# Projections of two attention stages as three fp32r products of high and low parts

### What does this kernel compute?

```python
def _L0_attn_ref(resid, W_Q, W_K, W_V, W_out, b_out):
    q = jnp.einsum('bsd,dhe->bshe', resid, W_Q)      # 256 -> 16 x 64
    q = q.reshape(batch, seq, N_GROUPS, GROUP_SIZE, D_HEAD)
    k = jnp.einsum('bsd,dge->bsge', resid, W_K)      # 256 -> 8 x 64
    v = jnp.einsum('bsd,dge->bsge', resid, W_V)
    scores = jnp.einsum('bqgre,bkge->bgrqk', q, k) / jnp.sqrt(jnp.float32(D_HEAD))
    causal_mask = jnp.triu(jnp.ones((seq, seq), bool), k=1)
    scores = jnp.where(causal_mask, jnp.float32(-1000000.0), scores)
    probs = jax.nn.softmax(scores, axis=-1)
    z = jnp.einsum('bgrqk,bkge->bqgre', probs, v)
    z = z.reshape(batch, seq, N_HEADS, D_HEAD)
    out = jnp.einsum('bshe,ehd->bsd', z, W_out) + b_out
    return out

def _L0_xattn_ref(x, context, Wq, Wk, Wv, Wout, bout):
    q = (x @ Wq).reshape(b, n, HEADS, DIM_HEAD)       # 256 -> 8 x 64
    k = (context @ Wk).reshape(b, m, HEADS, DIM_HEAD) # 192 -> 8 x 64
    v = (context @ Wv).reshape(b, m, HEADS, DIM_HEAD)
    sim = jnp.einsum('bihd,bjhd->bhij', q, k) * SCALE
    attn = jax.nn.softmax(sim, axis=-1)
    out = jnp.einsum('bhij,bjhd->bihd', attn, v).reshape(b, n, HEADS * DIM_HEAD)
    return out @ Wout + bout

x = _layernorm(x + _L0_attn_ref(x, ...), axis=-1)
x = _layernorm(x + _L0_xattn_ref(x, ctx_768, ...), axis=-1)
```

### Which lines change?

- Weights of stages 0 and 1 are split once, when the stage begins: ScalarE writes the high part (a copy to fp32r), VectorE the low part (whole minus high), six pieces each. TensorE waits for all of them.
- The transposed tokens of a row go to the score banks 0 and 1. ScalarE copies both banks to `x_high`; VectorE then makes `x_low` by a subtraction from the same banks.
- Each item is a chain of six fp32r products, two each of high x high, low weight x high token and high weight x low token, in place of two fp32 products (four records).
- In stage 1 GpSimd splits the context (96x1024) into `c_high` and `c_low`, ahead of the row's normalisation of probabilities.
- For space, `weights_odd` shrinks from 13100 to 5392 columns, and the weights of stages 3 and 5 and some tiles of stages 3 and 5 are placed in `weights_more`, `weights_even` and elsewhere, allocated after stage 1.

```diff
+take_part = carve(nc.alloc_sbuf_tensor(f"arena_{l}_parts", [P, 10240], FP32R))
+...
+x_high, x_low = take_part(KT, T), take_part(KT, T)
+c_high, c_low = (take_part(2, T)[0:96], take_part(2, T)[0:96]) if context else (x_high, x_low)
 ...
 @block.tensor
     wait_weights(pe, l)
+    pe.wait_ge(consts_loaded, 32)
+    pe.wait_ge(weights_high, 6)
+    pe.wait_ge(weights_low, 6)
+    def tokens_item(b, first):
+        pe.wait_ge(L.tokens_loaded, 16 * (b + 1))
+        for k in range(KT):
+            if not first:
+                pe.wait_ge(L.exp_done, b * QT * heads)
+            for t in range(QT):
+                last = nc.tensor.transpose(L.S[k][:, t * P:(t + 1) * P], L.tokens[:, t, k * P:(k + 1) * P], L.ident)
+            last.then_inc(L.item_ready[k], 1)
+    def product(b, n, out, pairs, low_ready):
+        parts = [(wh, xh) for wh, wl, xh, xl in pairs] + [(wl, xh) for wh, wl, xh, xl in pairs] + [(wh, xl) for wh, wl, xh, xl in pairs]
+        e = n % 2
+        pe.wait_ge(L.item_copied[e], at(b, L.per[e], n // 2))
+        for i, (w_, x_) in enumerate(parts):
+            if i == 2 * len(pairs):
+                low_ready()
+            last = nc.tensor.matmul(out, w_, x_, start=(i == 0), stop=(i == len(parts) - 1))
+        last.then_inc(L.item_ready[e], 1)
     def project(b, first):
-        pe_transpose_tokens(nc, pe, L, b, first)
-        wait_items_copied(pe, L, b, 1)
-        if context:
-            pe.wait_ge(L.context_loaded, 16 * (b + 1))
-        for c in range(qn):
-            pe_item(nc, pe, L, b, Q0 + c, L.J[(Q0 + c) % 2], [(wq[:, k, c * P:(c + 1) * P], L.xT[:, k, :]) for k in range(KT)])
+        tokens_item(b, first)
+        if not first:
+            pe.wait_ge(L.y_added, QT * (b - 1))
+        pe.wait_ge(xh_ready, 2 * (b + 1))
+        ...
+        for c in range(qn):
+            cols = slice(c * P, (c + 1) * P)
+            product(b, Q0 + c, L.J[(Q0 + c) % 2],
+                    [(high["q"][:, k, cols], low["q"][:, k, cols], x_high[:, k, :], x_low[:, k, :]) for k in range(KT)], x_low_ready)
 ... (keys and values alike)
 def copy_items(eng, e, b):
-    copy_transposed(nc, eng, L, b, e)
+    for k in range(KT):
+        if e == 0:
+            wait_item(eng, L, b, k)
+            nc.scalar.activation(x_high[:, k, :], L.S[k], ACT.Copy).then_inc(xh_ready, 1)
+        else:
+            eng.wait_ge(xh_ready, at(b, KT, k + 1))
+            nc.vector.tensor_tensor(x_low[:, k, :], L.S[k], x_high[:, k, :].bitcast(F32), ALU.subtract).then_inc(L.item_copied[k], 1)
 @block.scalar
+    for name in ("q", "k", "v"):
+        for k in range(2):
+            nc.scalar.activation(high[name][:, k, :], whole[name][:, k, :], ACT.Copy).then_inc(weights_high, 1)
 @block.vector
+    for i, name in enumerate(("q", "k", "v")):
+        for k in range(2):
+            dve.wait_ge(weights_high, 2 * i + k + 1)
+            nc.vector.tensor_tensor(low[name][:, k, :], whole[name][:, k, :], high[name][:, k, :].bitcast(F32), ALU.subtract).then_inc(weights_low, 1)
 @block.gpsimd
+    def split_context(b):
+        pool.wait_ge(L.context_loaded, 16 * (b + 1))
+        for e in range(2):
+            pool.wait_ge(L.item_ready[e], b * L.per[e])
+        apart(pool, L.passed["pool"])
+        nc.gpsimd.tensor_scalar(c_high, L.context, 1.0, 1.0, ALU.mult, ALU.mult).then_inc(ch_ready, 1)
+        pool.wait_ge(ch_ready, b + 1)
+        apart(pool, L.passed["pool"])
+        nc.gpsimd.tensor_tensor(c_low, L.context, c_high.bitcast(F32), ALU.subtract).then_inc(cl_ready, 1)
```

More of the change, by code:

```diff
@@ L35 @@
 T_LAG, PV_LAG = 3, 4
-ARENA = 25600
+ARENA = 23300
 def at(b, per, k):
@@ L488, in psum @@
             return root.enter_context(nc.psum_tensor(name, [P, T], F32))
-        weights_odd = sbt("weights_odd", [P, 13100])
+        weights_odd = sbt("weights_odd", [P, 5392])
         consts = sbt("consts", [P, 160])
@@ L510, in build @@
         weights_loaded = [root.enter_context(nc.semaphore(f"weights_loaded_{i}")) for i in range(6)]
+        late = {}
         before_last = ExitStack()
@@ L560, in build @@
         bring(2, "l0f_gates", t, 16)
[L561 to L575, removed]
         t = carve(weights[0])
@@ L588, in build, with place_late_weights @@
         take_rest_of_even_4 = t
+        def place_late_weights():
+            more = nc.alloc_sbuf_tensor("weights_more", [P, 7708], F32)
+            t = carve(weights[1])
+            bring(3, "l1a_wg", t, KT, D)
+            bring(3, "l1a_wv", t, KT, D)
+            bring(3, "l1a_wo", t, 4, D)
+            bring(3, "l1a_pick", t, 4, P)
+            bring(3, "l1a_bg", t, D)
+            bring(3, "l1a_bv", t, 4)
+            bring(3, "l1a_bo", t, D)
+            late["rest"], late["more"] = t, carve(more)
+            t = carve(weights[1])
+            bring(5, "l1f_w2", t, 15, D)
+            bring(5, "l1f_gate", t, KT, 8)
+            bring(5, "l1f_expert_rows", t, 12, P)
+            t = carve(more)
+            bring(5, "l1f_wy", t, KT, 1920)
+            bring(5, "l1f_wg", t, KT, 1920)
         def load_weights(sp, l):
@@ L666, in wide_attention @@
                 halves_made = L.sem("halves_made")
+                take_part = carve(nc.alloc_sbuf_tensor(f"arena_{l}_parts", [P, 10240], FP32R))
+                high, low = {}, {}
+                for name, width in (("q", 64 * heads), ("k", 64 * kv_heads), ("v", 64 * kv_heads)):
+                    high[name], low[name] = take_part(2, width), take_part(2, width)
+                x_high, x_low = take_part(KT, T), take_part(KT, T)
+                c_high, c_low = (take_part(2, T)[0:96], take_part(2, T)[0:96]) if context else (x_high, x_low)
+                weights_high, weights_low, xh_ready = L.sem("weights_high"), L.sem("weights_low"), L.sem("xh_ready")
+                ch_ready, cl_ready = L.sem("ch_ready"), L.sem("cl_ready")
                 if causal:
@@ L674, in wide_attention @@
                     wq, wk, wv, wo, bo = w["l0x_wq"], w["l0x_wk"][0:96], w["l0x_wv"][0:96], w["l0x_wo"], w["l0x_bo"]
-                    src = L.context
                 else:
                     wq, wk, wv, wo, bo = w["l0a_wq"], w["l0a_wk"], w["l0a_wv"], w["l0a_wo"], w["l0a_bo"]
-                    src = L.xT
+                whole = {"q": wq, "k": wk, "v": wv}
+                kv_rows = 96 if context else P
+                for name in ("k", "v"):
+                    high[name], low[name] = high[name][0:kv_rows], low[name][0:kv_rows]
                 L.bias = bo.unsqueeze(1).broadcast_to([P, QT, D])
@@ new lines, in project, with x_low_ready, c_low_ready @@
+                        def project(b, first):
+                            tokens_item(b, first)
+                            if not first:
+                                pe.wait_ge(L.y_added, QT * (b - 1))
+                            pe.wait_ge(xh_ready, 2 * (b + 1))
+                            def x_low_ready():
+                                for e in range(2):
+                                    pe.wait_ge(L.item_copied[e], at(b, L.per[e], 1))
+                            def c_low_ready():
+                                pe.wait_ge(cl_ready, b + 1)
+                            src_low_ready = c_low_ready if context else x_low_ready
+                            for c in range(qn):
+                                cols = slice(c * P, (c + 1) * P)
+                                product(b, Q0 + c, L.J[(Q0 + c) % 2],
+                                        [(high["q"][:, k, cols], low["q"][:, k, cols], x_high[:, k, :], x_low[:, k, :]) for k in range(KT)], x_low_ready)
@@ L700, in project @@
                             if context:
-                                pe.wait_ge(L.context_loaded, 16 * (b + 1))
-                            for c in range(qn):
-                                pe_item(nc, pe, L, b, Q0 + c, L.J[(Q0 + c) % 2], [(wq[:, k, c * P:(c + 1) * P], L.xT[:, k, :]) for k in range(KT)])
+                                pe.wait_ge(ch_ready, b + 1)
                             for c in range(kn):
-                                pe_item(nc, pe, L, b, K0 + c, L.J[(K0 + c) % 2], [(wk[:, k, c * P:(c + 1) * P], src[:, k, :]) for k in range(2)])
+                                cols = slice(c * P, (c + 1) * P)
@@ L706, in project @@
+                                product(b, K0 + c, L.J[(K0 + c) % 2],
+                                        [(high["k"][:, k, cols], low["k"][:, k, cols], c_high[:, k, :], c_low[:, k, :]) for k in range(2)], src_low_ready)
                             for t in range(QT):
-                                pe_item(nc, pe, L, b, V0 + t, L.J[(V0 + t) % 2][:, 0:64 * kv_heads],
-                                        [(src[:, k, t * P:(t + 1) * P], wv[:, k, :]) for k in range(2)])
+                                rows = slice(t * P, (t + 1) * P)
@@ L710, in attend @@
+                                product(b, V0 + t, L.J[(V0 + t) % 2][:, 0:64 * kv_heads],
```

(36 more changed lines are left out.)

### What does the profiler show before the change?

The page is one execution under the profiler, slowest core; times in us unless marked ns, Lnnn a source line. Parts: engine busy times, 40 slices in busy tenths (PEclk is TensorE's granted clock), DMA queues, the critical chain, the costliest instruction groups (busy, mean ns, idle before and its releaser), DMA issues. The chain is left out here.

```text
span 4732.4 us, 72067 instructions
## 1 busy us (share of the span) xinstructions
PE 4178.9 (88%) x20364; PEld 2507.6 (53%) x20364; DVE 2389.4 (50%) x6374; ACT 1766.8 (37%) x4341; POOL 1207.3 (26%) x2195
## 2 busy tenths in 40 slices
PE   8999999998899987878877999997799999699998
PEld 4555555554444445656654555554333333487877
DVE  4444444554554555545554565564476665334343
ACT  4333334443443441111113665664255555211111
POOL 2222223332232333323323565554000000000000
PEclk9999999999999997888888897997699998899999
DMA  1000000001000100000001010001544342000000
GB/s 62 14 14 14 14 5 9 14 10 61 28 22 17 33 9 32 14 27 13 13 22 39 25 33 23 28 28 29 162 108 122 98 106 56 30 18 22 18 22 14
DMA packets 132763, 168.68 MB, mean 36 GB/s; under 512 B 20852, under 2 KB 95348, under 8 KB 131700
## 3 DMA queue, kind: packets, MB, share of 16 engines
q1 hardware_dynamic: 132600, 166.92, 12.2%
HBM read 114.91 MB, written 51.38 MB: 35 GB/s over the span
## 5 line engine op out<-in xcount | busy, mean ns | idle before, releaser
L344 POOL TENSOR_SCALAR arena<-arena 128x512 f32<-128x512 f32 (+3 forms) x800 | 467.2, 586 | 1306.5 <-DVE arena L457 1241.2
L436 ACT ACTIVATE arena<-bank,arena 128x512 f32<-128x512 f32 (+3 forms) x768 | 440.5, 579 | 307.3 <-DVE arena L453 303.7
L453 DVE TENSOR_REDUCE arena<-bank 128x1 f32<-128x512 f32 (+3 forms) x768 | 415.9, 547 | 214.4 <-PE bank L379 133.3
L1310 DVE TENSOR_REDUCE arena<-bank 128x1 f32<-128x512 f32 x512 | 340.1, 688 | 214.5 <-PE bank L1083 209.1
L389 PE MATMUL bank<-consts,arena 128*128 128x128 f32 x2304 | 367.1, 286 | 79.5 <-POOL arena L344 74.2
L227 POOL TENSOR_TENSOR small<-small,consts 128x4 f32<-128x4 f32 x48 | 48.8, 1018 | 1449.6 <-DVE small L207 1438.0
L1237 ACT ACTIVATE arena<-bank 128x512 f32<-128x512 f32 x512 | 296.1, 597 | 293.7 <-PE bank L1094 279.9
L375 PE MATMUL bank<-arena 64*128 64x512 f32 (+3 forms) x1536 | 392.2, 535 | 9.6 <-ACT arena L436 7.6
L389 PEld LDWEIGHTS bank<-consts,arena 128*128 128x128 f32 x2304 | 245.1, 141 | 228.6 <-issue 121.9
L1499 PE MATMUL bank<-experts_parts 128*128 128x512 f32 x1440 | 350.8, 394 | 15.0 <-DVE experts_parts L1621 14.4
L156 ACT ACTIVATE arena<-bank 128x512 f32<-128x512 f32 (+1 forms) x152 | 90.8, 597 | 721.7 <-PE bank L126 319.2
(11 more groups left out here) (259 smaller groups left out, 7413.5 us busy)
## 6 DMA issues: line engine op xcount, KB each, us to landing
tokens_after<-result SPq DMA_DIRECT2D x40, 512.0 KB, 3.2
tokens<-tokens_after SPq DMA_DIRECT2D x40, 512.0 KB, 4.1
residual<-tokens_after SPq DMA_DIRECT2D x40, 512.0 KB, 3.9
l1x_q_rows<-arena_parts SPq DMA_DIRECT2D x24, 512.0 KB, 3.8
l1x_k_rows<-arena_parts SPq DMA_DIRECT2D x24, 512.0 KB, 3.8
arena_parts<-l1x_q_rows SPq DMA_DIRECT2D x64, 192.0 KB, 4.5
arena_parts<-l1x_k_rows SPq DMA_DIRECT2D x64, 192.0 KB, 5.0
arena<-l1a_inverse_rows SPq DMA_DIRECT2D x128, 64.0 KB, 2.0
```

The lines of the kernel that those rows point to most:

```text
L344: nc.gpsimd.tensor_scalar(pr, pr, A.rinv[:, u:u + 1], 1.0, ALU.mult, ALU.mult).then_inc(A.probs_ready, 1)
L436: nc.scalar.activation(A.probs[:, u % P_SLOTS, 0:nk], A.S[u % PAIR_BANKS][:, 0:nk], ACT.Exp, bias=A.negmax[:, u:u + 1], accum_out=A.sums[: ...
L453: nc.vector.tensor_reduce(A.negmax[:, u:u + 1], A.S[u % PAIR_BANKS][:, 0:nk], AX, ALU.max, negate=True).then_inc(A.negmax_ready, 1)
L1310: nc.vector.tensor_reduce(negmax[g % 2][:, qt, column:column + 1], S[turn_of(n)], AX, ALU.max, negate=True).then_inc(max_done, 1)
```

### How long did it take before?

| | value |
|---|---|
| time, median of 3 runs (lowest to highest) | 4712.79 us (4709.93 to 4718.97) |
| the profiled execution, its span | 4734.27 us, 4732.4 us |
| busy share: PE, DVE, ACT, POOL | 88%, 50%, 37%, 26% |
| 17.7 to 1709.6 us: projection matmuls of stages 0 and 1 (L126) | 1024 records, 592 ns each (overlapping) |
| stage 0, 20 to 1050 us: PE busy, granted clock | 947.98 us of 1030, 0.98 |
| stage 1, 1080 to 1740 us: PE busy, granted clock | 595.53 us of 660, 0.99 |
| ACT and DVE, one 128x512 eviction (L156, L157) | 597 and 691 ns |
| POOL, residual and bias, 128x1024 (L183) | 2351 ns |
| PE begins stage 0 (transposed tokens) | at 14.51 us |
| PE begins stage 1 | at 1083.71 us, after 13.00 us idle for tokens |
| between the end of the token transposes and the first projection, row 1 of stage 1 | PE idle for 0.83 us |

### What was predicted before the run?

The prediction took TensorE alone to set the time while it projects, two fp32 products costing 1.72 us an item. It summed 4713 - 76 + 6 + 8.5 to about 4652 us, range 4636 to 4676 with 8 chances in 10.

### Did it help?

New time over old: 0.9866, so faster.

The changed kernel takes 4647.26 us (median of 4 runs, 4639.09 to 4667.92), against 4714.56 us for the kernel before in the same measurement. The ratio is 0.9866, 95% interval 0.9839 to 0.9893: 67 us less (50 to 76 by the interval), faster beyond the noise.

What follows compares the result with a forecast made beforehand.

Steps and rivals of the forecast that it cites:

- The items: Projections of stages 0 and 1: six fp32r products replace two fp32, saving 0.34 us an item, 76 us over 224 items.
- The allowance of 0.02 us for starts: Projection items: six fp32r products make 1.36 us, taken as 1.38 us with a little for the starts.
- the evictions fit under the items: Projection items: an eviction with its waits, near 1.1 us, fits under the other bank's 1.38 us.
- The turn from transposes to products: Before each row's projection: ScalarE's high copies, then VectorE's first subtraction, add about 0.4 us for 16 rows, 6 us.
- The later start: Head of stages 0 and 1: splitting weights delays the first transposes about 7.5 us in stage 0, 1 us in stage 1.
- GpSimd's split of the context hides: Stage 1: the context's split, near 4 us, ends under the values, transposes and queries.
- The places of weights and tiles change nothing: Moved weights and tiles: they change no order, and the sum holds no term for them.
- The feared case: Stages 0 and 1: clock falls from 0.98 to 0.87, some 1540 us grow 12%, about 4840 us; any slowdown given 0.03.

### Why was the prediction right?

The forecast was 4652 us, 4636 to 4676, and the kernel took 4647.26 us, against 4714.56 us before. The main cause of the gain is the price of the projection's products on TensorE, on a stretch where TensorE alone sets the pace: six fp32r products cost 1.36 us where two fp32 products cost 1.72 us. With two more fp32r products in every item, 448 in all, and nothing else changed, the kernel was 109 us slower, or 0.24 us each; in the trace each cost 0.226 us. With the projections of stage 0 alone in fp32r products it took 4671.88 us, 42 us less than before, and stage 1 had its old length of 711.7 us.

Point by point:

- **The items, forecast 76 us less (0.34 us for each of 224).** In the trace the step from the first product to the output product fell by 5.65 us a row in stage 0 and by 4.17 us a row in stage 1, over 8 rows each 79 us. The price of an fp32r product in the last stage of the kernel before, 0.227 us, held here. The allowance of 0.02 us for starts wasn't needed: VectorE's evictions of every second item (L157 in the lines below) start 2.72 us apart, 1.36 us an item, and they follow waits for TensorE of 2.53 and 2.03 us. So the evictions fit under the items, as forecast. The Trainium skill's page "FP8 and Floating Point Precision", section "TensorE Precision Notes", says that a true fp32 product is four passes of high and low parts. The trace nearly agrees: 0.86 us is 3.8 times 0.227 us. The change leaves out the fourth of them, low x low; with it put back, the kernel took 4756 us and the gain was gone.

Timeline of ScalarE and VectorE after, stage 1 (start, length, [idle before <- releaser]):

```profile
1115.46 1.09 ACT L788 ACTIVATE arena_parts<-bank 128x512 fp32r<-128x512 f32 x2 [5.59 <-PE bank L723]
1116.10 1.29 DVE L791 TENSOR_TENSOR arena_parts<-bank,arena_parts 128x512 fp32r<-128x512 f32 x2 [0.52 <-ACT arena_parts L788]
1119.91 0.69 DVE L157 TENSOR_SCALAR arena<-bank 128x512 f32<-128x512 f32 x1 [2.53 <-PE bank L734]
1122.63 0.69 DVE L157 TENSOR_SCALAR arena<-bank 128x512 f32<-128x512 f32 x1 [2.03 <-PE bank L734]
```

- **The turn from transposes to products, forecast 0.4 us more a row, 6 us: too dear.** The forecast took two steps in a chain, ScalarE's high part and then VectorE's low part, where one had stood. At full clock in stage 1 the step from the first transpose to the first product went from 1.92 us (1164.99 to 1166.91) to 2.07 us (1114.77 to 1116.84), 0.15 us more; over 16 rows 2 us. The two steps are there, but they start earlier: of the waits of the first product the one that ends last is for the first subtraction, and the copy ahead of it (from 1115.46 us) runs under the second group of transposes. Before, the last wait was for VectorE's eviction of the second bank, which could begin only when the second group had ended. So VectorE's step begins 1.33 us after the first transpose now and began 1.13 us after it before:

```profile
1164.99 1.09 PE L117 MATMUL bank<-consts,tokens 128*128 128x128 f32 x8
1166.12 0.69 DVE L157 TENSOR_SCALAR xT<-bank 128x512 f32<-128x512 f32 x1 [0.33 <-PE bank L117]
```

The banks of the transposed tokens have no part in it: with the tokens passed through the item banks again, as before, the kernel took 4642.34 us (ratio to the kernel before 0.9843, 0.9811 to 0.9875) and the step was 2.06 us.

- **The later start, forecast 7.5 us in stage 0 and 1 us in stage 1.** TensorE began stage 0 at 20.24 us where it had begun at 14.51 us, 5.7 us later (with the new places alone and fp32 products it began at 15.60 us, so this start differs by about 1 us between executions); in stage 1 the step from the issue of the tokens' load to the first transpose went from 4.15 us to 4.81 us, 0.7 us more. So the reason was the one given, and the two together, 6.4 us, were 2 us less than forecast. The start of the kernel after, timeline of all engines but the weight loads:

```profile
12.64 1.28 ACT L811 ACT_TABLE_LOAD   x1 [12.64 <-DMA weights_even<-in_l0a_bo_dram]
13.94 4.08 ACT L811 ACTIVATE arena_parts<-weights_even 128x1024 fp32r<-128x1024 f32 x6
15.10 4.77 DVE L827 TENSOR_TENSOR arena_parts<-weights_even,arena_parts 128x1024 fp32r<-128x1024 f32 x6 [9.73 <-ACT arena_parts L811]
20.24 1.94 PE L723 MATMUL bank<-consts,tokens 128*128 128x128 f32 x8 [20.24 <-DVE arena_parts L827]
```

TensorE waits for VectorE's last low part, and its first work is the transposes, which need no weights at all: the table load and the split lie on the path here. The table load isn't new, though. Before, it ran at 15.68 us, in the turn of the first row, and that turn took 3.21 us against 2.62 us after; the first product came 5.1 us later (17.72 and 22.86 us).

- **GpSimd's split of the context hides, as forecast.** In the second row of stage 1 it ran from 1109.41 to 1112.97 us, mostly under the values (1111.19 to 1114.77 us), and ended before the first transpose; of the projection's waits none is put down to it.
- **The places of weights and tiles change nothing, as forecast.** The new places alone, with both stages in fp32, took 4722.56 us, ratio 1.0021 (0.9996 to 1.0046).
- **The clock did not turn against it.** The feared case was that more fp32r products bring stages 0 and 1 to a granted clock of 0.87, near 4840 us. They were granted 0.98 and 0.98, where the kernel before had 0.97 and 0.99.

The terms as measured, -79 + 2 + 6, give 71 us less, where 61 were forecast: the items gave 3 us more, and the turns cost 4 us and the starts 2 us less. The medians differ by 67 us, 50 to 76 by the interval, so they can't tell these sums apart.

One further term was not in the forecast, the attention between the projections, whose code is the same. Added up over the timeline of TensorE for the eight rows (each from its first scores to the token transposes that follow, the last row to its output), it took 695.4 us in stage 0 before and 689.8 us after, 5.6 us less, and 448.5 and 451.9 us in stage 1, 3.4 us more. That makes stage 0 gain more than the terms say and stage 1 less: with the projections (79.3 us less, first rows included), the turns at whatever clock they had (34.9 and 34.8 us) and the starts it gives the 75 us by which stages 0 and 1 were shorter. In stage 0 the attention took 695.4 us with the new places alone too, and 689.1, 689.1 and 690.6 us in three other kernels with fp32r products there. The rows of attention differ with the granted clock: after, one that was granted 1.00 took 85.1 us (298.9 to 384.0 us) and one that was granted 0.96 took 87.7 us (172.0 to 259.7 us). That the clock fell less in stage 0 because of the change is only likely, since one execution of each kernel was profiled; the last section has more.

### What carries over to other kernels?

Where TensorE runs without a gap and the evictions wait for it, exchanging an fp32 product for three fp32r products of high and low parts saved a fifth of its time here (0.86 to 0.68 us), and a fourth fp32r product, at 0.226 us, cost more than all of that. Read the price of the new product from a dense stretch of the same trace, count the items, and add what the splitting costs at the head of the stage; ask whether the first instruction of a stage really needs what it waits for (no run here let the transposes go first). Before booking a difference in stages that the change doesn't alter, look at how much those stages differ between executions of one code.

### What did the runs show of the hardware?

The granted clock of TensorE falls at most turns from attention to projection, and by how much differs from row to row. Windows around the end of a row's attention and its transposes, before, then after; the column after the last bracket is the granted clock:

```profile
520.00:530.50 10.50, 7.65 (x34) 4.12 (x32) 2.94 (x6) 2.23 (x5) 1.39 (x2) 0.67 0.00 0
784.00:793.00 9.00, 7.22 (x32) 3.82 (x32) 2.02 (x4) 1.46 (x5) 1.10 (x2) 0.62 0.00 0
916.00:926.40 10.40, 7.58 (x33) 4.14 (x32) 2.85 (x6) 2.13 (x5) 1.39 (x2) 0.67 0.00 0
```

```profile
252.00:262.00 10.00, 7.48 (x33) 3.88 (x33) 2.80 (x6) 2.07 (x5) 0.85 (x2) 0.66 0.00 0
378.00:387.50 9.50, 6.46 (x41) 4.09 (x40) 3.72 (x9) 2.84 (x6) 1.38 (x2) 1.00 0.00 0
503.00:511.90 8.90, 6.38 (x32) 3.23 (x32) 2.75 (x6) 2.10 (x5) 0.88 (x2) 0.81 0.00 0
627.00:636.00 9.00, 5.27 (x36) 3.13 (x36) 4.14 (x10) 3.35 (x8) 1.94 (x3) 1.00 0.00 0
```

What TensorE did before the fall is the same in both: groups of four transposes with waits of 0.4 to 0.8 us for GpSimd between them, and a wait of 0.97 us before the values. The same waits stand in the turn from 378.0 us, which was granted 1.00. In the kernel before, the seven such windows of stage 0 were granted 0.62 to 0.83; after, 0.66 twice, 0.81 three times and 1.00 twice. The price can be read from the transposes of the tokens, eight records in every row: 1.78 us in the last of the windows shown of before and 1.09 us in the second of after, and the values ahead of them, sixteen records, 4.53 us against 2.37 us. 1.2 GHz is the lower of the two levels, and a mean such as 0.67 is a stretch in which both occurred. The Trainium skill's page "TensorE: Matmul & The Clock Gate", Part 1, says that the throttled state is the default and that activity releases it, and that the moment of release varies from run to run; the traces agree in so far as the same code was granted 0.66 in one row and 1.00 in another of the same execution. The shorter projections shift the turns to other moments of the run; that this is why the clock fell less in stage 0 and a little more in stage 1 isn't shown. Stages 3 and 4, which no kernel here changed in their work, were granted 0.85 to 0.87 and 0.90 to 0.92 and took 803 to 821 us and 738 to 748 us with it.
